# Prologue order, weights by pair of heads, and new step orders in a two-layer attention and state-space kernel

**Trace summary.** One profiled execution on the slowest core, in us unless ns is written; L12 is line 12 of the kernel. 1 busy time (PEld: TensorE's weight loads), 2 busy tenths in 40 slices (PEclk: granted clock), 3 DMA queues, 4 the chain that ended last, 5 costly groups with the idle time before them and its releaser, 6 DMA issues.

```text
span 238.2 us, 4134 instructions; the slowest of 8 cores (233.4 to 238.2 us)
## 1 busy us (share of the span) xinstructions
PE 197.8 (83%) x1404; PEld 125.1 (53%) x1404; DVE 149.5 (63%) x429; ACT 138.2 (58%) x306; POOL 49.1 (21%) x53
## 2 busy tenths in 40 slices
PE   6399985995919999999599566999999799978863
PEld 2165551552717766656236344875667344546453
DVE  2355696675482467698937745334455639989973
ACT  2136618086576159556885985626667664981290
POOL 2006424014035000016710331540000000006300
PEclk9859999578876999999999955699999999999995
DMA  6812308960000000023312000000000000000001
GB/s 126 271 71 88 132 19 289 314 225 22 22 0 3 1 6 0 0 91 133 132 44 47 4 1 3 0 3 3 0 0 1 3 0 0 0 3 0 3 0 45
DMA packets 5013, 12.54 MB, mean 53 GB/s; under 512 B 864, under 2 KB 1408, under 8 KB 4736
## 3 DMA queue, kind: packets, MB, share of 16 engines
q1 hardware_dynamic: 4992, 12.28, 16.4%
HBM read 6.74 MB, written 0.26 MB: 29 GB/s over the span
## 4 chain that ended last, share of the span: by engine, by line
PE 39%; DVE 22%; ACT 21%; issue 7%; DMA 5%; POOL 2%; SPq 1%; DVEq 0%; ACTq 0%
ACT PT L1063 4%; DVE MS L1290 4%; PE bank L488 4%; PE bank L470 4%; DVE nmax L1388 4%; DMA MS<-tables 3%; PE bank L531 3%; DVE heads L1581 3%; PE bank L748 3%; PE bank L503 3%; ACT L881 2%; PE quad L612 2%; ACT MS L989 2%; PE quad L634 2%; DMA swapped<-sines 2%
## 5 line engine op out<-in xcount | busy, mean ns | idle before, releaser
L1631 POOL TENSOR_TENSOR QK<-QK,swapped 128x512 f32<-128x512 f32 x16 | 21.5, 1357 | 59.4 <-DMA swapped<-sines 59.2
L989 ACT ACTIVATE MS<-MS,fnm 128x128 f32<-128x128 f32 x64 | 24.9, 389 | 11.6 <-DVE fnm L1298 10.7
L1657 POOL TENSOR_TENSOR MS<-MS,frs 128x512 f32<-128x512 f32 x16 | 17.0, 1061 | 54.9 <-DVE frs L1301 54.9
L1290 DVE CUSTOM_DVE_ANT_0 MS<-bank,W,qn 128x128 f32<-128x128 f32 x64 | 18.7, 348 | 9.8 <-PE bank L470 8.5
L488 PE MATMUL bank<-W,MS 128*128 128x128 f32 x64 | 14.4, 365 | 9.1 <-POOL MS L1657 6.9
L952 ACT ACTIVATE squares<-bank 128x512 f32<-128x512 f32 x16 | 9.5, 594 | 19.6 <-DVE sines L1249 19.3
L1388 DVE TENSOR_REDUCE nmax<-quad 128x4 f32<-128x1024 f32 x16 | 18.8, 1217 | 2.9 <-PE quad L612 2.6
L470 PE MATMUL bank<-QK 64*64 64x64 f32 (+2 forms) x256 | 16.4, 311 | 2.9 <-DVEq L1297 2.4
L1063 ACT ACTIVATE PT<-quad 128x1024 f32<-128x1024 f32 x16 | 15.5, 1019 | 5.6 <-PE quad L634 5.2
L1305 DVE COPY squares<-bank 128x256 f32<-128x256 f32 x16 | 6.8, 425 | 16.4 <-PE bank L507 16.3
L470 PEld LDWEIGHTS bank<-QK 64*64 64x64 f32 (+1 forms) x256 | 11.9, 174 | 8.0 <-issue 5.7
(11 more groups left out here) (214 smaller groups left out, 434.3 us busy)
## 6 DMA issues: line engine op xcount, KB each, us to landing
swapped<-sines SPq DMA_DIRECT2D x32, 128.0 KB, 2.1
W<-w SPq DMA_DIRECT2D x1, 1562.0 KB, 14.7
W<-w SPq DMA_DIRECT2D x1, 1561.5 KB, 9.8
V<-V SPq DMA_DIRECT2D x8, 128.0 KB, 2.5
W<-w SPq DMA_DIRECT2D x1, 793.5 KB, 4.9
W<-w SPq DMA_DIRECT2D x1, 594.5 KB, 10.7
W<-w SPq DMA_DIRECT2D x1, 512.0 KB, 6.9
MS<-tables SPq DMA_DIRECT2D x1, 512.0 KB, 8.2
```

What stands on the lines that cost most here:

```text
L989: m = A(P, P, ACT.Exp, bias=pair_rows(fnm, b, s)[:, i:i + 1], accum_out=pair_rows(fsum, b, s)[:, i:i + 1])
L1290: dve.tensor_tensor_reduce(pair(MS, b, s)[:, c], t[:, a:a + 128], wt("band")[:, i % 2 * 128:i % 2 * 128 + 128], qn[:, 2 * b + i % 2, h:h + ...
L1631: gp.tensor_tensor(QK[:, p, :, tokens(b)], QK[:, p, :, tokens(b)], swapped[:, b, k % NSIN, :, :], ALU.add)\
L1657: gp.tensor_tensor(P, P, pair_rows(frs, b, s - 1).unsqueeze(2).to_broadcast([128, 4, 128]), ALU.mult)\
```

**Timings so far.**

| What | Value |
|---|---|
| Time, median of 2 runs | 240.23 us (240.01 to 240.45) |
| Profiled execution, its own time | 239.78 us |
| Its span, slowest core (all: 233.4 to 238.2) | 238.2 us |
| TensorE (PE) busy | 197.8 us, 83% |
| VectorE (DVE) busy | 149.5 us, 63% |
| ScalarE (ACT) busy | 138.2 us, 58% |
| GpSimd (POOL) busy | 49.1 us, 21% |
| Mean granted TensorE clock on that core | 0.894 |

**Task.**

```python
xn = _layernorm(x)
s = attention(xn)                  # 16 heads of 8, keys and values from a latent of 32
g = silu(local_transformer(xn))    # 2 layers: 8 heads of 64, window 64, rotary; then a gated MLP
x = x + s * g
xn = _layernorm(x)
s = mamba2(xn)                     # convolution, state-space recurrence, gated norm, projection
g = silu(mixture(xn))              # 8 experts, the best 2 mixed per sequence
x = x + s * g

# in each layer of local_transformer:
q, k, v = split(shift_token(x) @ wqkv)
q, k = rotary_xpos(l2norm(q) * qs, l2norm(k) * ksc)
x = x + local_attention(q, k, v) @ wo
h = layernorm(shift_token(x)) * lg + lb
a, g = split(h @ w1 + b1)
x = x + (a * gelu(g)) @ w2 + b2
```

**Patch.** On VectorE, the copy of the transposed input into `hT` now stands ahead of the scaling of the rotary tables. The weights of q and k are stored by pair of heads, 128 columns of q beside 128 of k, and those of the first local layer come as two spans of 256 KB each, pairs 0 and 1 ahead of the tables and pairs 2 and 3 behind them. `MERGE` and `C_STEPS` hold the same steps in other orders. Waits for weights find their span by a name, and some are now stated for both sequences.

```diff
-        [("fq0", INNER), ("fk0", INNER)],
+        [(f"fqk0_{p}", 256) for p in range(2)],
+
+        [(f"fqk0_{p}", 256) for p in range(2, FP)],
...
 C_STEPS = [
     ("c_dt", 0), ("c_expert", 0), ("c_expert", 1), ("c_dt", 1), ("c_conv", 0), ("c_conv", 1), ("c_conv_bc",),
-    ("c_decay", 0), ("c_expert", 2), ("c_decay", 1), ("c_z",), ("c_mix", 0), ("c_mix", 1), ("c_expert", 3),
-    ("c_rows",), ("c_weight", 0), ("c_mix", 2), ("c_weight", 1), ("c_weight", 2), ("c_decay", 2), ("c_expert", 4),
-    ("c_decay", 3), ("c_state", 0), ("c_squares", 0), ("c_state", 1), ("c_state", 2), ("c_state", 3), ("c_mix", 3),
-    ("c_state", 4), ("c_y", 0), ("c_mix", 4), ("c_state", 5), ("c_weight", 3), ("c_state", 6), ("c_state", 7),
-    ("c_expert", 5), ("c_expert", 6), ("c_expert", 7), ("c_out", 0), ("c_y", 1), ("c_mix", 5), ("c_weight", 4),
-    ("c_weight", 5), ("c_squares", 1), ("c_mix", 6), ("c_weight", 6), ("c_mix", 7), ("c_gate",), ("c_end", 0),
-    ("c_weight", 7), ("c_rstd",), ("c_end", 1), ("c_out", 1),
+    ("c_decay", 0), ("c_expert", 2), ("c_decay", 1), ("c_z",), ("c_mix", 0), ("c_rows",), ("c_mix", 1),
+    ("c_weight", 0), ("c_weight", 1), ("c_mix", 2), ("c_weight", 2), ("c_weight", 3), ("c_decay", 2), ("c_decay", 3),
+    ("c_weight", 4), ("c_expert", 3), ("c_state", 0), ("c_state", 1), ("c_state", 2), ("c_state", 3), ("c_mix", 3),
+    ("c_expert", 4), ("c_y", 0), ("c_mix", 4), ("c_y", 1), ("c_expert", 5), ("c_state", 4), ("c_state", 5),
+    ("c_mix", 5), ("c_weight", 5), ("c_expert", 6), ("c_mix", 6), ("c_state", 6), ("c_state", 7), ("c_mix", 7),
+    ("c_squares", 0), ("c_expert", 7), ("c_out", 0), ("c_squares", 1), ("c_gate",), ("c_out", 1), ("c_weight", 6),
+    ("c_end", 0), ("c_end", 1), ("c_rstd",), ("c_weight", 7),
 ]
 MERGE = (
-    "a110a011a00a11a1101a100100a00101100101a10a01a10a011a001a010a1101a000011a1a100101101a0a1a01a0a0a1a010"
-    "ac010101"
+    "00a110a01aa1a11a10101a01a1010a10a01010101a0100a10101a101a010a101a0a11011000a001010a10a1a0a01a01a010a"
+    "0110011c"
 )
...
+        def weights(name):
+
+            at, _ = place[name]
+            return weights_in[next(i for i, (a, e) in enumerate(spans) if a <= at < e)]
...
             def f_proj(l, b, p):
-                if p == 0 and b == 0:
-                    pe.wait_ge(weights_in[(1, 6)[l]], 16)
+                if p == 0 or p == 2 and l == 0:
+                    pe.wait_ge(weights(f"fqk{l}_{p}"), 16)
...
-                mm(t[:, 0:SEQ], wt(f"fq{l}")[:, p * 128:p * 128 + 128], hT[:, b, :], start=True, stop=True)
-                mm(t[:, SEQ:], wt(f"fk{l}")[:, p * 128:p * 128 + 128], hT[:, b, :], start=True,
-                   stop=True).then_inc(full, 1)
+                mm(t[:, 0:SEQ], wt(f"fqk{l}_{p}")[:, 0:128], hT[:, b, :], start=True, stop=True)
+                mm(t[:, SEQ:], wt(f"fqk{l}_{p}")[:, 128:256], hT[:, b, :], start=True, stop=True).then_inc(full, 1)
...
-                rotary(0)
                 dve.wait_ge(*bank_filled("xnT"))
                 t, free = bank_to_read("xnT")
                 dve.tensor_copy(hT[0:64, :, :], rows2(t[0:64, :])).then_inc(S["first_low"], 1)
+                rotary(0)
                 dve.wait_ge(setup, 2)
...
             load(0)
             load(1)
             sp.dma_start(rope0, tables).then_inc(tables_in, 16)
-            load(2)
-            load(3)
+            for i in range(2, 5):
+                load(i)
...
-                    for i in range(4, len(spans)):
+                    for i in range(5, len(spans)):
                         load(i)
```

More of the change, by code:

```diff
@@ L85, in layout @@
         if l > 0:
-            rest = [(n, INNER) for n in ("fq", "fk", "fv")] + rest
-        parts.append([(f"{n}{l}", w) for n, w in rest])
+            rest = [(f"fqk{l}_{p}", 256) for p in range(FP)] + [(f"fv{l}", INNER)] + rest
+        parts.append([(n if n[:3] in ("fqk", "fv1") else f"{n}{l}", w) for n, w in rest])
     parts.append([("inp", 2 * DI + 2 * NS + MH), ("cw", XCONV * TAPS), ("cwb", (XBC - XCONV) * TAPS * 128),
@@ L385, in first_x @@
                 warm(3, VA[:, :, :].rearrange("p t v -> p (t v)")[:, 0:TOK])
-                pe.wait_ge(weights_in[0], 16)
+                pe.wait_ge(weights("ident"), 16)
                 pe.wait_ge(*bank_free("xnT"))
@@ L420, in k_norm @@
             def k_norm(l, b, g):
-                if l == 0 and b == 0 and g == 0:
-                    pe.wait_ge(weights_in[2], 16)
+                if l == 0 and g == 0:
+                    pe.wait_ge(weights("block"), 16)
                 pe.wait_ge(S["squared", b], l * FP + 2 * g + 2)
@@ L522, in f_wo @@
             def f_wo(l, b):
-                if l == 0 and b == 0:
-                    pe.wait_ge(weights_in[4], 16)
-                    pe.wait_ge(weights_in[5], 16)
+                if l == 0:
+                    pe.wait_ge(weights("mean"), 16)
+                    pe.wait_ge(weights("fo0"), 16)
                 pe.wait_ge(S["f_oT", b], (l + 1) * FP)
@@ L570, in a_proj @@
             def a_proj():
-                pe.wait_ge(weights_in[3], 16)
+                pe.wait_ge(weights("wl"), 16)
                 pe.wait_ge(S["xn"], 1)
@@ L688, in c_weights @@
             def c_weights():
-                pe.wait_ge(weights_in[7], 16)
+                pe.wait_ge(weights("inp"), 16)
                 pe.wait_ge(c_setup, C_SETUP)
@@ L940, in c_weights @@
                 log_exp()
-                act.wait_ge(weights_in[7], 16)
+                act.wait_ge(weights("inp"), 16)
                 A(neg_a, neg_a, ACT.Exp).then_inc(c_setup, 1)
@@ L1015, in f_mlp @@
                 table_of(ACT.Gelu)
-                if b == 0:
-                    act.wait_ge(weights_in[5 + l], 16)
+                act.wait_ge(weights(f"fo{l}"), 16)
                 for c in range(HC):
@@ L1031, in a_proj @@
             def a_proj():
-                act.wait_ge(weights_in[3], 16)
+                act.wait_ge(weights("wl"), 16)
                 act.wait_ge(consts, CONSTS)
@@ L1195, in c_weights @@
             def c_weights():
-                dve.wait_ge(weights_in[7], 16)
+                dve.wait_ge(weights("inp"), 16)
                 for j in range(2):
@@ L1220, in first_x @@
                 dve.tensor_copy(hT[0:64, :, :], rows2(t[0:64, :])).then_inc(S["first_low"], 1)
+                rotary(0)
                 dve.wait_ge(setup, 2)
             def rotary(l):
-                dve.wait_ge(weights_in[0], 16)
+                dve.wait_ge(weights("ident"), 16)
                 dve.wait_ge(tables_in, 16)
@@ L1273, in f_att @@
                 if s == 0:
-                    dve.wait_ge(weights_in[2], 16)
+                    dve.wait_ge(weights("block"), 16)
                     dve.wait_ge(S["q_rnorm", b], 2 * (l + 1))
@@ L1330, in f_ln @@
                 dve.wait_ge(S["ln_rstd", b], 3 * (l + 1))
-                if b == 0:
-                    dve.wait_ge(weights_in[5 + l], 16)
+                dve.wait_ge(weights(f"fo{l}"), 16)
                 TT(h, h, rst[:, tokens(b)], ALU.mult).then_inc(S["f_affine", b], 1)
@@ L1634, in c_weights @@
             def c_weights():
-                gp.wait_ge(weights_in[7], 16)
+                gp.wait_ge(weights("inp"), 16)
                 for i, j in enumerate(range(XCONV, XBC)):
@@ L1805, in host_layout @@
         q, k, vv = qkv[:, :INNER], qkv[:, INNER:2 * INNER], qkv[:, 2 * INNER:]
-        put(f"fq{l}", interleaved(q.T).T)
-        put(f"fk{l}", interleaved(k.T).T)
+        q, k = interleaved(q.T).T, interleaved(k.T).T
+        for p in range(FP):
+            put(f"fqk{l}_{p}", np.concatenate([q[:, p * 128:p * 128 + 128], k[:, p * 128:p * 128 + 128]], 1))
         put(f"fv{l}", vv)
```

**Outcome.** The changed kernel takes 229.0 us (median of 11 runs, lowest 227.44) against 240.36 us in the runs of the kernel before on the same chips. The profiled execution took 228.89 us, with a span of 227.1 us on its slowest core (222.4 to 227.1 over the eight).

What follows compares the result with a forecast made beforehand. The prediction took the rotary tables' landing to bound the prologue and a chain of hand-overs the middle. From 240.2 us it took 3.0 for the prologue and 1.2 for the end, giving 236.0 us, range 230.5 to 241.5.

Steps and rivals of the forecast that it cites:

- the new interleaving of the three streams: Middle of the kernel, a chain of hand-overs: another order can lengthen or shorten a stretch by several us; counted as zero.
- the prologue: Start of the kernel: copying the input before scaling the tables starts the first rotation 3.7 us sooner, 3.0 us kept.
- the end: Last part of the kernel: the second sequence's output projection moves to where TensorE waits for the last sums, gaining 1.2 us.
- The projections also run at full clock: Prologue: TensorE works through a former gap, so its next projections should not run at the reduced clock; no separate size.
- the output projection of the second sequence: End: 1.72 us on the chain behind transposes of 1.00 us; placed in TensorE's wait, 1.2 us of it gone.
- The preparation of weights: End: 0.49 us of VectorE moves behind the last normalisation, where the second layer waits for it; nothing gained.
- The slow outcome that the prediction named: Interleaving leaves TensorE waiting in one more lower-clock stretch, costing some 9 us: 245.5 us; slower by over 2% given 0.12.

**Why the prediction was wrong.**

The forecast was 236.0 us with a range of 230.5 to 241.5, and the kernel takes 229.0. The direction was right. The step that failed is the one that counted the new interleaving of the three streams as zero: it is worth 7.0 us. What was counted besides, 3.0 us for the prologue and 1.2 us for the end, fits in sum: with the old merge string, that is without the new interleaving, the changed kernel takes 236.0 us, 4.1 less than the kernel before on the same chip, where 4.2 were counted.

**The main cause is the interleaving.** With the old merge string alone put back into the changed kernel, it takes 236.0 us; with the old prologue alone put back, 231.9. So the string brings 7.0 us and the prologue 2.9. In the traces the second layer became about 1.1 us shorter (45.4 to 44.3 us, medians of the cores); its new order was not undone by itself, nor was the storage of the weights by pair. Together that is 11.0 of the 11.4 us measured. The first local layer's part of the string brings about half (232.8 us with the new string there and the old one behind it), the rest of it the other half.

**What the interleaving does.** In the local attentions TensorE waits, between short groups of products, for the softmax on the other engines, and its granted clock falls to half. In the MLPs behind them it is busy almost without a gap (for 11.7 of 12.2 us in the first layer of the changed kernel). Steps of the 16-head attention that stand between local attention steps fill the waits, leave the MLP stretch, and keep TensorE active. This was shown for the first local layer. Three such steps (and a fourth, to keep their order) were moved from its attention to its MLP: the kernel slowed from 229.0 to 235.9 us. The attention, which had lost some 3.4 us of work, grew by 2.1 us (median of the cores): on the slowest core TensorE stayed at 0.50 of its clock, 1.2 GHz, through 66 to 76 us, where the changed kernel has 1.00, 2.4 GHz; over the eight cores it was 0.50 to 0.75 against 1.00. With 48 products whose results nobody reads in the former places of the three steps, and the real ones still behind, the clock from 66 to 76 us was 1.00 again, the attention took 36.4 us as against 37.0 in the changed kernel and 39.1 with the steps moved alone, and the kernel took 232.9 us. More work made it 3.0 us faster, which waits alone cannot explain, since no real step changed its place between these two kernels. Of the 6.9 us, then, 3.0 come back with the activity of TensorE alone and 3.9 do not. The Trainium skill, "TensorE: Matmul & The Clock Gate", section "What's actually happening", says that "the default state is throttled, and activity releases the throttle"; the trace agrees, 0.50 of the clock without those products and 1.00 with them.

What does not come back lies behind the attention. The MLP stretch is 2.3 us longer, of which some 0.9 us are new waits. The stretch from the first projection of the second local layer to its first scores, where the fourth step now stands, is 3.3 us longer. Both stay so with the empty products.

That experiment shows the mechanism for these steps; it is not a division of the 7.0 us between the old and the new string, whose first layers differ by some 3 us and in other ways too. That the same mechanism makes the new string faster than the old is inferred from the traces. With the old string back in the changed kernel, the first local attention takes 37.4 us with two steps of maxima or exponentials in it, at a mean clock of 0.83; with the new string it takes 37.0 us with four, at 0.86. The second takes 41.7 us at 0.80 with the old string and 40.0 us at 0.87 with the new one, with four such steps either way (all medians of the cores). For the second layer no steps were moved.

**The prologue was forecast well.** It was said that the copy ahead of the tables lets the projections start at about 8.5 us and the first rotation at 10.4, that the tables come nearly 1 us earlier, and that 3.0 us are kept. They start at 8.42 and 10.35 us, the tables come 0.9 us earlier, and 2.9 us reach the end. That the 2.9 lie so near the 3.0 is in part chance: 0.7 of 3.7 us were taken off for VectorE's rotations, but at the median core the first rotation starts only 3.2 us sooner, and nearly all of that is kept. The projections also run at full clock, as forecast: a pair takes 0.59 us where it took 1.06 (before, then after).

```profile
12.90 1.06 PE L415 MATMUL bank<-hT,W 128*128 128x256 f32 x2
```

```profile
8.92 0.59 PE L423 MATMUL bank<-hT,W 128*128 128x256 f32 x2
```

**The end was right in size by luck and wrong in place.** It was said that the output projection of the second sequence, 1.72 us, leaves the chain of waits and gives 1.2 us. The second layer did become 1.1 us shorter, but the projection is still on the chain, with 1.71 us at 220.54 us: it only stands ahead of the last transposes instead of behind them. From the last SiLU to the end the profile has 8.4 us before and after. The gain lies ahead of it, presumably in the new order of decay, weight and expert steps; which of them brings it was not tried. The preparation of weights was said to move behind the last normalisation, where the second layer would wait for it. It did move there (181.57 to 182.25 us), but the second layer does not wait for it: TensorE is busy until then with six products that the kernel runs ahead of that layer and nobody reads, and starts the layer at 182.56 us.

**The range was too narrow for what it left out.** The prediction itself said that such an order can move a stretch by several us, and then allowed 5.5 us either way for everything together. The undone halves of the string show how far it can go: the old places of the 16-head steps in the new local order take 254.2 us, the old local order with the new places 246.7, against 236.0 with the old string as a whole. The slow outcome that the prediction named, one more attention stretch of waits at the lower clock, did not come with this string; its 245.5 us are 0.5 more than its own terms, 236.0 and 9, add up to.

**What the profile of before would have given.** From 40 to 80 us it has TensorE busy for 30.8 of 40 us at a mean clock of 0.74, and from 84.7 to 100 us for 14.9 of 15.3 us at 1.00 (stretch, length, busy time of PE, PEld, DVE, ACT and POOL, clock, DMA share, GB/s):

```profile
40.00:80.00 40.00, 30.81 (x312) 20.50 (x314) 24.21 (x98) 23.16 (x84) 8.67 (x8) 0.74 0.33 106
84.70:100.00 15.30, 14.94 (x97) 10.13 (x96) 10.64 (x22) 12.17 (x19) 0.00 (x0) 1.00 0.01 2
```

Each step of some 1.1 us that moves from the second stretch into the first is 1.1 us off the second, at little or no cost to the first, if the order of the rest bears it. Expanding the two strings shows it: between the first scores of local layer 0 and its last output projection stand two steps of maxima before the change, and three of maxima and one of exponentials after it. That speaks for a gain, which a count of zero left out. It is no forecast by itself: counted over both local attentions, the new string has eight such steps there and the old one six, but the mixture of the old local order with the new places has eight too, and it took 246.7 us. What made that mixture slow was not traced.

**What to carry to other kernels.**

Where independent streams are merged into one order on TensorE, mark the stretches in which it waits at a reduced clock and those in which it is busy at full clock, and see which steps the new order moves from the second into the first. Such a move is worth trying, but its count alone does not give the time; a step placed in a wait may cost less than nothing, since it also keeps the clock up. An interleaving is one object: half of a good one can be worse than either whole, so a part of it is tested by moving a few steps, not by mixing two orders. The busy share of TensorE did not tell these kernels apart (82 to 86% from 229 to 254 us). Its busy time for the same products told the extremes apart (193.9 us in the fastest, 207.6 in the slowest), but lay at 197.1 to 197.8 us in four kernels of 232.8 to 240.4 us; the clock by stretch showed where the time went. The Trainium skill, "Perfetto Trace Analysis", section "Identifying the Most-Contended Engine", holds that matmul busy share is no good measure of how close a kernel is to its limit; these shares agree, at 85% in the fastest kernel and 82% in one that took 25 us longer.

**What the runs showed of the hardware that was not expected.**

48 matrix products added to a kernel of 235.9 us, with no result used, made it 232.9 us. A group of 16 such products took 2.09 us while the clock was low and 1.15 us once it was high, and in their wake the 32 products of the next scores took 1.70 instead of 2.82 us.

The cores of one execution, with the same program and sizes, differ: by 2.9 to 9.3 us in eleven executions of the changed kernel, and by 3.3 to 8.0 us in four with the old merge string, so the new string does not narrow it. Those with a higher mean clock tend to be the faster ones: in an execution of the changed kernel that took 230.24 us, one core took 219.2 us at 0.955 and another 228.5 us at 0.923. The time is that of the slowest core.
